# The four W1 products of a graph placed in pairs at LSTM steps 10 and 12, in two PSUM banks

### What does this kernel compute?

```python
h = relu(layernorm(x))
# L0: two graph convolutions, then four LSTMs over windows of 1..4 nodes
h = relu(adj @ (h @ Wg0 + bg0))
h = relu(adj @ (h @ Wg1 + bg1))
for p in 1, 2, 3, 4:
    h[last node of each window of p] = lstm_last(Wih[p-1], Whh[p-1], windows of p nodes)
x = x + h
# L1: normalised aggregation and two layers with batch norm over all graphs
agg = A_hat @ relu(layernorm(x))
h = relu(batchnorm(agg @ W1.T + b1))        # W1: 256 x 128
x = x + batchnorm(h @ W2.T + b2)
```

### What does the change do?

The W1 pieces 0 and 1 are computed at the end of step 10, behind the first part of the second convolution, and pieces 2 and 3 at the end of step 12. Pieces 0 and 2 use the first small bank, 1 and 3 the second. ScalarE evacuates them at steps 11 and 13, and VectorE takes their statistics at steps 12 and 13. The waits follow: the forget gate's bank and the convolution banks no longer wait for an evacuation, and the transposes of the next graph, which write the small banks, wait for pieces 2 and 3 each.

```diff
         def hid_bank(n, front):
-            return (small + small if front is None else acc + [small[0], gate_ps[FORGET]])[n]
+            return small[n % 2]
...
 # ScalarE, stage
-                    if back is not None and k in ((8, 9) if front is None else (9, 10)):
-                        first = 2 * (k - (8 if front is None else 9))
+                    if back is not None and k in ((8, 9) if front is None else (11, 13)):
+                        first = 0 if k in (8, 11) else 2
                         hidden(back, first, front)
                         hidden(back, first + 1, front)
...
 # VectorE, stage
-                    if k == (12 if front is not None else 11) and back is not None:
-                        hidden_stats(back)
+                    if k in ((12, 13) if front is not None else (10, 11)) and back is not None:
+                        hidden_stats(back, range(2) if k in (10, 12) else range(2, 4))
...
 # TensorE, step
-                    if k == P4 + 1 and q == FORGET:
-                        wait_past(pe, hid_set, g.count(4, 4 - 2 * 4))
...
 # TensorE, norm_transposed
-                    if c == 0:
-                        wait_past(pe, hid_set, g.count(4, 3 - 4 * 4))
+                    wait_past(pe, hid_set, g.count(4, 3 + c - 4 * 4))
...
 # TensorE, bank_free
-                    wait_past(pe, hid_set, g.count(4, c + 1 - 3 * 4))
...
 # TensorE, hidden
-                if front is None:
-                    pe.wait_ge(hid_set, g.count(4, n - 1))
-                elif n < 2:
-                    pe.wait_ge(feat1, front.count(NC, n + 1))
-                elif n == 2:
-                    pe.wait_ge(y_summed, front.count(2 * NC, NC + 1))
+                if front is None or n >= 2:
+                    wait_past(pe, hid_set, g.count(4, n - 1))
                 else:
-                    pe.wait_ge(gate_read, g.count(NG, 2 * NG + gate_used(P4 - 1, FORGET)))
+                    pe.wait_ge(y_summed, front.count(2 * NC, NC + n + 1))
...
 # TensorE, stage
                     if k == 9 and front is not None:
                         linear(front, 1, 0)
-                        if back is not None:
-                            hidden(back, 0, front)
                         linear(front, 1, 1)
-                        if back is not None:
-                            for n in range(1, 4):
-                                hidden(back, n, front)
...
                     if k == 10 and front is not None:
                         convolution_hi(front, 1, 0)
+                    if k in (10, 12) and front is not None and back is not None:
+                        hidden(back, k - 10, front)
+                        hidden(back, k - 9, front)
```

### Where does the old version spend its time?

How to read it: one execution, slowest core, us unless ns; L and a number is a source line. 1 busy time by engine, 2 the same in 40 slices (tenths; PEclk the granted TensorE clock), 3 DMA queues, 4 the chain that set the end, 5 groups by cost and what they waited for, 6 DMA issues and landing times.

```text
span 715.0 us, 11719 instructions
## 1 busy us (share of the span) xinstructions
PE 673.1 (94%) x3860; PEld 586.7 (82%) x3860; DVE 509.8 (71%) x1241; ACT 335.2 (47%) x715; POOL 80.6 (11%) x64
## 2 busy tenths in 40 slices
PE   7989999799999999999999999999999999999975
PEld 7768888788898889988999799888988988988434
DVE  6767675777478767876677767866687568687675
ACT  5336345434544444534544454444544464532925
POOL 1030021022102030113002300202010002010000
PEclk8999999899999999999999999999999999999997
DMA  8730000000000100000000100010000000002308
GB/s 314 219 74 1 1 1 1 0 1 1 1 0 1 60 1 1 1 30 32 0 0 0 59 0 0 0 59 0 1 2 1 1 1 1 1 1 90 145 1 235
DMA packets 25562, 23.95 MB, mean 33 GB/s; under 512 B 2225, under 2 KB 19505, under 8 KB 25521
## 3 DMA queue, kind: packets, MB, share of 16 engines
q1 hardware_dynamic: 23360, 22.81, 9.7%
q10 hardware_dynamic: 2160, 0.61, 0.4%
HBM read 15.03 MB, written 8.39 MB: 33 GB/s over the span
## 4 chain that ended last, share of the span: by engine, by line
issue 47%; PE 33%; DVE 11%; POOL 4%; ACT 3%; DMA 1%; SPq 0%; POOLq 0%; DVEq 0%; ACTq 0%
PE bank L909 5%; PE bank L911 5%; PE bank L910 5%; PE bank L971 5%; PE bank L972 4%; PE bank L986 4%; PE bank L937 2%; POOL norm L347 2%; POOL rstd L408 2%; DMA xa<-adj_t_dram 1%; PE bank L964 1%; ACT cell_tanh L482 1%; DVE rec L693 1%; DVE cell L682 1%; ACT gate L477 1%
## 5 line engine op out<-in xcount | busy, mean ns | idle before, releaser
L477 ACT ACTIVATE gate<-bank,bias 128x258 f32<-128x258 f32 (+1 forms) x392 | 171.4, 504 | 205.1 <-PE bank L911 204.5
L909 PE MATMUL bank<-state_hi,wih_hi 128*128 128x258 f32 (+1 forms) x392 | 122.3, 312 | 8.8 <-DVE state_lo L590 5.8
L911 PE MATMUL bank<-state_hi,wih_lo 128*128 128x258 f32 (+1 forms) x392 | 118.4, 302 | 0.0
L910 PE MATMUL bank<-state_lo,wih_hi 128*128 128x258 f32 (+1 forms) x392 | 118.4, 302 | 0.0
L971 PE MATMUL bank<-adj_hi,y_hi 128*128 128x512 f32 x256 | 102.2, 399 | 0.4 <-DVE y_hi L588 0.4
L972 PE MATMUL bank<-adj_lo,y_hi 128*128 128x512 f32 x256 | 101.6, 397 | 0.0
L693 DVE TENSOR_TENSOR rec<-gate,cell_tanh 128x258 f32<-128x258 f32 (+1 forms) x104 | 56.2, 540 | 55.7 <-ACT cell_tanh L482 55.7
L909 PEld LDWEIGHTS bank<-state_hi,wih_hi 128*128 128x128 f32 x392 | 74.5, 190 | 14.1 <-DVE state_lo L590 6.7
L482 ACT ACTIVATE cell_tanh<-cell 128x258 f32<-128x258 f32 (+1 forms) x112 | 50.6, 452 | 74.5 <-DVE cell L682 54.4
L910 PEld LDWEIGHTS bank<-state_lo,wih_hi 128*128 128x128 f32 x392 | 74.9, 191 | 2.9 <-issue 0.2
L911 PEld LDWEIGHTS bank<-state_hi,wih_lo 128*128 128x128 f32 x392 | 74.7, 190 | 0.0
(11 more groups left out here) (157 smaller groups left out, 1223.7 us busy)
## 6 DMA issues: line engine op xcount, KB each, us to landing
hidden_scratch<-hb SPq DMA_DIRECT2D x16, 256.0 KB, 2.0
hidden<-hidden_scratch SPq DMA_DIRECT2D x4, 1024.0 KB, 9.1
out_dram<-xa SPq DMA_DIRECT2D x16, 256.0 KB, 3.1
xa<-adj_t_dram SPq DMA_DIRECT2D x7, 512.0 KB, 8.9
xa<-x_dram SPq DMA_DIRECT2D x7, 512.0 KB, 7.2
xa<-x_dram SPq DMA_DIRECT2D x2, 256.0 KB, 3.7
h<-adj_t_dram SPq DMA_DIRECT2D x1, 512.0 KB, 11.0
whh_first_stage<-whh_t_dram SPq DMA_DIRECT2D x2, 256.0 KB, 11.2
```

The costliest lines, as they stand in the source:

```text
L477: act.activation(gate[:, q, st.own], gate_ps[q][:, 0:n], ACT.Tanh if q == CELL else ACT.Sigmoid, bias=bias[:, (st.p - 1) * GATES + q:(st.p ...
L909: pe.matmul(bank, a_hi, b_hi, start=first, stop=False)
L910: pe.matmul(bank, a_hi, b_lo, start=False, stop=False)
L911: return pe.matmul(bank, a_lo, b_hi, start=False, stop=last)
```

### What were the times without the change?

| | before |
|---|---|
| median of 3 runs | 717.3 us (714.95 to 717.96) |
| profiled execution, its time | 716.83 us |
| profiled execution, span of the core | 715.0 us |
| TensorE busy | 673.1 us (94%) |
| VectorE busy | 509.8 us (71%) |
| ScalarE busy | 335.2 us (47%) |
| GpSimd busy | 80.6 us (11%) |
| mean granted TensorE clock | 0.985 |

### What was expected?

TensorE was taken to bound five stages: 2.8 us of pieces less 2.0 us gives 0.8 us, or 1.3 us with a longer step 12 wait; 1.1 us taken, 5.5 us in five stages, 722.8 us (718.8 to 726.0).

### What happened to the run time?

New time over old: 1.0072, so slower.

The kernel with the change takes 721.8 us (median of 6 runs, 720.95 to 724.02) against 717.48 us for the kernel before (6 runs, 714.76 to 718.93). The ratio of the runs is 1.0072, with a 95% interval of 1.0054 to 1.0091: it is slower by 0.7%. The means differ by 5.2 us, the medians by 4.3 us.

A forecast was written before the change was run, and what follows sets the result against it.

The forecast's parts named there:

- TensorE's sequence bounds the stages: In the five changed stages TensorE waits little, about 0.8 us and 0.6 us per stage, so lengthening its sequence lengthens the stage.
- TensorE idles until the state of step 9 is there: Ahead of step 10, TensorE stands idle for over a microsecond until the state's low part is ready; step 10 starts 2.0 us earlier.
- The four pieces cost 2.8 us behind the convolutions: The four W1 pieces come back behind convolutions at 0.69 us each, 2.8 us in all per stage.
- The wait at step 12 grows by up to 0.5 us: TensorE reaches step 12 about 0.5 us earlier, so its wait there may grow from 0.6 to 1.1 us.
- a chain that is pinned: Case where GpSimd's work pins the chain behind step 11, with its 1.87 us cast: net 1.3 us more per stage.
- ScalarE and VectorE have room: At steps 11 to 13 both engines have room, and the small banks are read well before the next transposes.
- the second term: Growth of TensorE's wait at step 12, taking the net per stage from 0.8 us to as much as 1.3 us.

### Why was the prediction right?

The kernel was predicted at 722.8 us, between 718.8 and 726.0, and took 721.8, against 717.48 before. The main cause is the one that was forecast: the pieces had filled the time in which TensorE waits for the state of step 9, and behind the convolutions they cost more, 2.76 us per stage, than their leaving step 9 gave back, 2.03 us. The steps of the prediction:

- *TensorE's sequence bounds the stages.* Shown. Before the change, TensorE waited only for a bias addition (4.0 us in five stages) and for a split at step 12 (2.3 us in four). Two unused products of the size of a W1 piece, put at step 12, lengthened the stage by their full 1.39 us.
- *With the pieces gone from step 9, TensorE idles until the state of step 9 is there, so step 10 starts only 2.0 us earlier.* Shown. TensorE was idle for 1.6 us ahead of step 10 in each of the five stages, 8.0 us in all. Step 10 started 3.57 us after the Wg1 product where it had been 5.60 us, so 2.03 us earlier. Two unused W1-sized products in this place left the stage at 78.06 us (78.03 without them): that stretch is free for TensorE. With two of the four pieces put back there and the other two left at step 12, the kernel took 712.66 us.
- *The four pieces cost 2.8 us behind the convolutions.* Measured: 1.39 us for two at step 10 and 1.37 us for two at step 12 (415.07 to 416.44 us), 2.76 us in all.
- *The wait at step 12 grows by up to 0.5 us, since TensorE comes there earlier and the chain behind step 11 may be held by GpSimd; the forecast took a value in the middle, 0.3 us.* The wait grew by 0.3 us, from 0.6 to 0.9 us, but that it came out in the middle is luck: the prediction weighed a chain that is pinned against one that isn't, and what came is a chain that is pinned to a pass which itself moved. TensorE issued the recurrent products of step 11 earlier, 11.32 us after the Wg1 product instead of 11.88, but the cast ended only 0.25 us earlier (17.55 after 17.80 us): it ends with GpSimd's second pass over the layer norm, which itself came 0.25 us earlier (15.43 after 15.68 us). With GpSimd's work moved behind step 11 the cast took 0.30 us in place of 1.87 and the wait was gone, at 716.21 us; so it is shown that GpSimd's passes make this wait. The Trainium skill says in "SBUF — State Buffer" (Who interferes with whom) that the port pair which VectorE shares with GpSimd is an exclusive lock, which whoever issues first gets for the whole instruction, that casts can contend for it, and that operations with two SBUF inputs contend with a GpSimd operation that reads SBUF. For the two long passes the trace agrees: the cast ended 0.15 us behind GpSimd's second pass, and an addition of two SBUF tiles, in the run with two pieces put back, took 1.94 us and ended 0.28 us behind the first pass (404.56 and 404.28 us). For GpSimd's 128 x 8 operation between them it doesn't, by the spans recorded: VectorE's addition beside it kept its 0.43 us.
- *ScalarE and VectorE have room for the later evacuation and statistics.* In none of the five stages did TensorE wait for the evacuation or the statistics, nor the next transposes for the small banks, and the run that kept half of the pieces late was faster than the kernel before.

The sum per stage: 2.76 us of pieces less 2.03 us at step 10, plus about 0.3 us at step 12, is 1.0 us; the trace has 78.03 - 76.95 = 1.08 us. Four stages with both terms and one with the first alone give 4.9 us; from the first Wg1 product of the five stages to the end the trace has 4.8 us, and the runs differ by 4.3 us (medians) and 5.2 us (means). The forecast took 1.1 us for all five stages, 5.5 us, and so counted the second term once too often: in the last stage no further graph is normalised, and step 12 doesn't wait.

What the prediction did not see: the change is two parts of opposite sign. With pieces 2 and 3 moved to step 12 and pieces 0 and 1 left at step 9, the stage took 76.02 us, 0.93 us less than before: the two pieces just fill the wait for the state, the wait of 0.8 us for the bias addition is gone, and the cast of step 11 slips out ahead of GpSimd's second pass, so the wait at step 12 falls from 0.6 to 0.2 us. How much of the gain belongs to each was not tested.

### What carries over to other kernels?

When filler work is moved out of a wait, the wait comes back, and the work costs its full price where it goes: here 2.76 us per stage were paid and 2.03 us gained. Move only as much as the engine would otherwise do beyond the end of that wait; here two of the four pieces were wanted at step 9, and with the other two alone moved the kernel took 712.66 us, less than the 717.48 us before. To ask whether a stretch is a wait or work, put unused work of a known price into it and the same work where the engine doesn't wait: here two unused products lengthened a stage by 0.03 us in the one place and by 1.39 us in the other, which settles it.

### What did the runs show of the hardware that was not expected?

- A wait costs TensorE more than its record says: the wait recorded with 0.90 us put 1.18 us between two starts that are otherwise 0.12 us apart, and with GpSimd's passes moved away from it the stage was 1.14 us shorter.
- GpSimd's operation on 128 x 8 elements took 1.82 us, nearly as long as its passes over 128 x 1024 (1.91 and 1.97 us), yet VectorE's additions and products beside it took their usual 0.42 to 0.43 us, and with two pieces put back a cast wholly beside it took 0.29 us; only the two long passes held VectorE, the first a product for 1.09 us, the second the cast for 1.87 us.
